# The ids of a one-hot embedding lookup stored once per partition, with a longer warm-up

## The chip, the cores and the metric

The kernel runs on one core of a Trainium2 chip. The metric is the device time of one launch in microseconds (us). The core has a matmul engine (TensorE, PE in the profile, its weight loads PEld), VectorE (DVE), ScalarE (ACT), GpSimd (POOL) and SyncE (SP), and 16 DMA engines that bring data from DRAM into the on-chip memory of 128 partitions (SBUF). Matmul results go to PSUM. The engines run on their own and meet at semaphores.

## The reference

For 512 samples, 32 features are looked up in 32 tables of 128-wide rows. All pairs of the 32 vectors are multiplied, and the 496 products go, with 16 dense inputs, through a tower of three layers:

```python
e = stack([tbl_f[ids[:, f]] for f in range(32)], axis=1)      # 512 x 32 x 128
dot = einsum('bnd,bmd->bnm', e, e)
z = dot[:, iu, ju]                                            # upper triangle, 496
h = concatenate([z, dense_ctx], axis=1)                       # 512 x 512
h = maximum(h @ W_top1 + b_top1, 0.0)
h = maximum(h @ W_top2 + b_top2, 0.0)
y = h @ W_top3                                                # 512 x 1
```

## The kernel before, in words

**Two ways to look up.** 14 small tables (at most 1,024 rows) are "hot": they are loaded whole, 512 KB each, and looked up on PE with one-hot matrices. The other 18 are "cold": GpSimd gathers their rows with 72 indirect DMAs (L296), three of which make a set, nine a block of 64 samples. There are 8 blocks, 0 to 7. PE turns each gathered tile (L544, a matmul with an identity, nine in a block) into the layout that the hot lookups have already, and ScalarE or VectorE copies it to `emb_t` (L312).

**Hot lookups.** They go in eight steps called duos, of 1, 2, 2, 2, 2, 2, 2 and 1 tables. For a duo, SyncE loads the ids of its tables, the same on all 128 partitions (`load_ids`, L231): 512 ids of 4 bytes for each table, so 256 KB for a duo of one and 512 KB for a duo of two. A table is cut in eight chunks of 128 rows. VectorE compares the ids with the row number that each partition stands for (L335) and so makes the one-hot matrix of a chunk, seven of the eight; ScalarE makes the eighth (L421, L424). ScalarE rounds the table to its `high` part (L411), VectorE subtracts to get `low` (L342), and PE multiplies both with the one-hot matrix (L561, L602). There are four one-hot buffers, and VectorE waits for PE to release one (`one_hot_used`).

In duos 0 and 1 the first four chunks are multiplied with `high` for all tables first, and then with `low`. The last table is looked up in two halves (L602), and after the first one the pair products begin.

**SyncE's queue at the start.** The transfers are issued in this order, one queue for all: row numbers of the gathers (`ids_firsts`), ids of duo 0, table 0, ids of duo 1, tables 1, 2, 3. Later ids wait until their buffer's compares are done, later tables until their buffer has been split. Two smaller loads and the compare numbers go out on ScalarE's queue.

**GpSimd.** After building the identity, it waits for the row numbers, which VectorE computes from `ids_firsts` (L327), and issues the 72 gathers in order. From block 4 on a set's gathers wait until the set four blocks earlier is transposed, as their buffer is the same.

**PE's order** is written out by hand: warm-up, duos 0 to 6 with some early transposes between them, half of duo 7, then for each block transposes (`transpose_block`), pair products (`gram_block`, L618) and for each pair of blocks the layers (L630, L647, L654). ScalarE (L469) and VectorE (L371) move the pair products. Near the end the order is: layer 1 of unit 1, transposes of block 6, gram of block 5, layer 2, gram of block 6, layer 3, layer 1 of unit 2, transposes of block 7, gram of block 7, layer 2, fill, layer 3, and the last unit.

**Warm-up.** `keep_busy(WARM_UP, ...)` at the head of PE's program multiplies the identity with itself (L526) into a part of PSUM that the first real product overwrites. It waits for the identity alone. Two stretches of fill later use the same line. A matmul of 32-bit floats is two instructions in the profile, so the 11 + 6 + 6 matmuls of L526 are 46 instructions.

On the host, the ids of the hot tables are laid out as one row, 14 x 512 numbers, and the load repeats that row for every partition:

```python
sp.dma_start(hot_id[j % 2][:, 0:n],
             hot_ids[:, DUO_AT[j] * n_batch:DUO_AT[j] * n_batch + n].broadcast_to([P, n])
             ).then_inc(hot_id_in[j % 2], 16)
```

Of the kernel before, what the change touches and what calls it, by code (L numbers as in the profile page):

```python
# [14 lines left out]
P = 128  # L15
# [9 lines left out]
DUO_AT = [sum(DUO_SIZES[:j]) for j in range(DUOS + 1)]  # L25
HOT = DUO_AT[DUOS]
# [24 lines left out]

SPREAD = 64

WARM_UP = 11

FILL = 6

# [30 lines left out]
def build_tower(nc, table, ids_firsts, hot_tables, hot_ids, row_numbers, dense_spread, w1, behind, w2,  # L88
                biases_w3, out):
    n_batch = out.shape[0]  # L90
# [10 lines left out]
    with ExitStack() as ctx:  # L101
        def sb(name, shape, dt=F32):
            return ctx.enter_context(nc.sbuf_tensor(name, shape, dt))
# [15 lines left out]
        hot_id = [sb(f"hot_id{w}", [P, 2 * n_batch], I32) for w in range(2)]  # L119
# [105 lines left out]
        @block.sync  # L225
        def _(sp):
            sp.dma_start(ids_firsts_sb[:], ids_firsts.rearrange("p (a n) -> p a n", a=2)).then_inc(ids_in, 16)

            def load_ids(j):
                n = DUO_SIZES[j] * n_batch  # L230
                sp.dma_start(hot_id[j % 2][:, 0:n],  # L231
                             hot_ids[:, DUO_AT[j] * n_batch:DUO_AT[j] * n_batch + n].broadcast_to([P, n])
                             ).then_inc(hot_id_in[j % 2], 16)

            def load_table(i):
                sp.dma_start(whole[i % WHOLES][:], hot_tables[i, :, :, :]).then_inc(table_in[i % WHOLES], 16)

            def next_ids(j):

                sp.wait_ge(one_hot_ready, LAST_CHUNK * (j - 1))  # L240
                sp.wait_ge(last_hot_ready, j - 1)
                load_ids(j)

            def next_tables(j):
                for i in range(max(DUO_AT[j], WHOLES), DUO_AT[j + 1]):

                    sp.wait_ge(low_ready, i - WHOLES + 1)
                    load_table(i)

            def place_parts():  # L250
                sp.wait_ge(dense_rounded, 1)
                sp.wait_ge(dense_split, 1)
                high_bits = spread_high[:].bitcast(F32)
                for which, order in ((0, (high_bits, high_bits, spread_low, spread_low)),
                                     (1, (high_bits, spread_low, high_bits, spread_low))):
                    for group, part in enumerate(order):
                        rows_of_group = parts_sb[group * n_dense:(group + 1) * n_dense, which, :]
                        sp.dma_start(rows_of_group.rearrange("r (b s) -> r b s", s=SPREAD), part[:, which, :]
                                     ).then_inc(parts_in, 16)

            load_ids(0)
            load_table(0)
            load_ids(1)
            for i in range(1, WHOLES):
                load_table(i)
            next_tables(2)
            for j in range(2, DUOS):
                next_ids(j)
                if j + 1 < DUOS:
                    next_tables(j + 1)  # L270
                if j + 2 == DUOS:
                    place_parts()
            sp.dma_start(w1_sb[:], w1.rearrange("p (c n) -> p c n", c=CHUNKS)).then_inc(weights_in, 16)
            sp.dma_start(w2_sb[:], w2.rearrange("(k p) n -> p k n", p=P)).then_inc(weights_in, 16)

            sp.dma_start(behind_sb[:], behind).then_inc(behind_in, 16)

            sp.wait_ge(y_ready, units)
            sp.dma_start(out.rearrange("b o -> o b"), y[:]).then_inc(stored, 16)
            sp.wait_ge(stored, 16)  # L280
# [242 lines left out]
        def _(pe):  # L523
            def keep_busy(steps, unused_ps):
                for _ in range(steps):
                    nc.tensor.matmul(unused_ps, identity[:], identity[:], start=True, stop=True)  # L526

            pe.wait_ge(identity_ready, 1)
            keep_busy(WARM_UP, h1_ps[:, 0, :])

# [234 lines left out]
```

## Time and profile before

| what | value |
|---|---|
| median of the runs shown | 123.85 us (122.95, 123.85, 124.66) |
| profiled execution, its own time | 123.2 us |
| its span, first to last instruction | 121.4 us |
| mean granted clock of TensorE | 0.986 |
| PE busy | 111.1 us, 92% of the span |
| VectorE busy | 90.9 us, 75% |
| ScalarE busy | 87.3 us, 72% |
| GpSimd busy | 77.6 us, 64% |
| DMA | 17.96 MB, mean 148 GB/s |

The profile is of one execution. Its span leaves out 1.8 us of the execution's own time that lie before the first and after the last instruction. Times inside a trace are counted from the span's start. A busy PE says little by itself, since matmuls overlap; the chain of waits, followed back from the last instruction, says who held up the end. The granted clock is the share of its full speed at which TensorE was allowed to run: 1.00 is 2.4 GHz, 0.50 is 1.2 GHz.

### The profile page before, as it was taken

Reading aid. Unit: us, or ns where it says so; the run is one execution under the profiler, and the core shown is the slowest. Engines: PE = TensorE matmul, PEld = TensorE weight load, DVE = VectorE, ACT = ScalarE, POOL = GpSimd, SP = SyncE. Lnnn points to the kernel's source line nnn. Section 1 sums busy time; section 2 is a strip of 40 time slices with the busy share of each in tenths; the row PEclk is TensorE's granted clock in tenths of the full one; section 3 lists DMA queues with packets and bytes.
Section 4 is the critical chain, followed back from the end, with each engine's and each line's share of the span. In section 5 each row is a group of like instructions: output and inputs, shape, how many; then the busy total and the mean of one; then the engine's idle time right before and its main releaser. Section 6 shows DMA issues by size and latency. Waiting matters only on the chain.

```text
span 121.4 us, 3882 instructions
## 1 busy us (share of the span) xinstructions
PE 111.1 (92%) x1606; PEld 94.5 (78%) x1606; DVE 90.9 (75%) x216; ACT 87.3 (72%) x210; POOL 77.6 (64%) x78
## 2 busy tenths in 40 slices
PE   4939998999999999999999899999999979797993
PEld 4926765778888888888897798989798859696990
DVE  3077979999999997979906699994999498729001
ACT  4055997395895979979596889866998599368322
POOL 2777788868777787778777677777767774000000
PEclk9997799999999999999999999999999999999999
DMA  2899967896979879699412122221212122000000
GB/s 65 255 396 396 324 189 279 212 381 151 313 258 259 338 177 297 124 225 367 117 43 69 45 69 50 57 57 49 69 45 65 51 62 59 0 5 0 0 0 1
DMA packets 8035, 17.96 MB, mean 148 GB/s; under 512 B 3153, under 2 KB 3921, under 8 KB 7890
## 3 DMA queue, kind: packets, MB, share of 16 engines
q1 hardware_dynamic: 5282, 12.93, 32.4%
q0 software_dynamic: 2304, 4.72, 14.7%
q8 instruction: 12, 0.20, 0.7%
q10 hardware_dynamic: 432, 0.07, 0.3%
q14 instruction: 5, 0.04, 0.1%
HBM read 17.45 MB, written 0.00 MB: 144 GB/s over the span
## 4 chain that ended last, share of the span: by engine, by line
PE 80%; ACT 8%; DMA 5%; issue 3%; DVE 2%; SPq 1%; DVEq 0%; ACTq 0%
PE hidden_ps L561 23%; PE gram_ps L561 17%; PE gram_ps L618 10%; PE hidden_ps L630 10%; PE turned L544 7%; ACT pairs L469 5%; DMA whole<-hot_tables_dram 5%; PE turned L630 3%; PE hidden_ps L602 2%; PE hidden_ps L647 2%; PE gram_ps L602 2%; PE gram_ps L696 1%; PE hidden_ps L654 1%; PE hidden_ps L526 1%; DVE one_hot L335 1%
## 5 line engine op out<-in xcount | busy, mean ns | idle before, releaser
L296 POOL DMA_INDIRECT rows<-table_dram,row_idx x72 | 76.9, 1068 | 23.5 <-issue 21.3
L335 DVE TENSOR_SCALAR one_hot<-hot_id,numbers_sb 128x1024 fp32r<-128x1024 int32 (+1 forms) x56 | 35.3, 685 | 4.5 <-DMA hot_id<-hot_ids_dram 3.0
L371 DVE COPY_PREDICATED pairs<-behind_sb,gram_ps 32x64 f32<-32x64 int32 x128 | 28.8, 225 | 9.1 <-ACT pairs L469 7.4
L469 ACT COPY pairs<-gram_ps 32x64 f32<-32x64 f32 x128 | 26.0, 203 | 6.6 <-PE gram_ps L618 4.8
L411 ACT CAST high<-whole 128x1024 fp32r<-128x1024 f32 x14 | 14.3, 1049 | 13.3 <-DMA whole<-hot_tables_dram 6.2
L342 DVE TENSOR_TENSOR low<-whole,high 128x1024 fp32r<-128x1024 f32 x14 | 17.0, 1217 | 2.2 <-ACT high L411 2.1
L561 PE MATMUL hidden_ps<-one_hot,high 128*128 128x512 f32 x49 | 16.4, 415 | 2.0 <-ACT high L411 2.0
L561 PE MATMUL hidden_ps<-one_hot,low 128*128 128x512 f32 x49 | 16.4, 416 | 0.1
L618 PE MATMUL gram_ps<-emb_t 128*32 128x32 f32 x1024 | 13.8, 199 | 2.2 <-ACT emb_t L312 1.0
L618 PEld LDWEIGHTS gram_ps<-emb_t 128*32 128x32 f32 x1024 | 11.5, 109 | 5.0 <-issue 3.2
L561 PE MATMUL gram_ps<-one_hot,high 128*128 128x512 f32 x42 | 12.8, 397 | 0.5 <-DVE one_hot L335 0.5
L561 PEld LDWEIGHTS hidden_ps<-one_hot,high 128*128 128x128 f32 x49 | 9.2, 196 | 4.8 <-DVE one_hot L335 2.7
L561 PE MATMUL gram_ps<-one_hot,low 128*128 128x512 f32 x42 | 12.8, 394 | 0.0
L630 PE MATMUL hidden_ps<-pairs,w_sb 128*128 128x128 f32 x96 | 12.5, 282 | 0.1
L630 PEld LDWEIGHTS hidden_ps<-pairs,w_sb 128*128 128x128 f32 x96 | 11.7, 192 | 0.7 <-issue 0.6
L312 ACT COPY emb_t<-turned 128x384 f32<-128x384 f32 x12 | 10.2, 901 | 2.0 <-PE turned L544 2.0
L561 PEld LDWEIGHTS hidden_ps<-one_hot,low 128*128 128x128 f32 x49 | 9.7, 199 | 2.5 <-issue 0.5
L544 PE MATMUL turned<-identity,rows 128*128 128x128 f32 x72 | 9.9, 275 | 0.0
L312 DVE COPY emb_t<-turned 128x384 f32<-128x384 f32 x12 | 9.2, 840 | 0.9 <-PE turned L544 0.8
L561 PEld LDWEIGHTS gram_ps<-one_hot,high 128*128 128x128 f32 x42 | 7.7, 188 | 2.8 <-DVE one_hot L335 1.4
L526 PE MATMUL hidden_ps<-identity 128*128 128x128 f32 x46 | 8.1, 348 | 1.6 <-POOL identity L286 1.5
L561 PEld LDWEIGHTS gram_ps<-one_hot,low 128*128 128x128 f32 x42 | 7.7, 188 | 2.1 <-issue 0.6
(66 smaller groups left out, 122.9 us busy)
## 6 DMA issues: line engine op xcount, KB each, us to landing
whole<-hot_tables_dram SPq DMA_DIRECT2D x14, 512.0 KB, 5.8
hot_id<-hot_ids_dram SPq DMA_DIRECT2D x6, 512.0 KB, 4.6
rows<-table_dram,row_idx POOLq DMA_INDIRECT x72, 3.6
w_sb<-w_dram SPq DMA_DIRECT2D x1, 1024.0 KB, 7.1
hot_id<-hot_ids_dram SPq DMA_DIRECT2D x2, 256.0 KB, 4.7
w_sb<-w_dram SPq DMA_DIRECT2D x1, 512.0 KB, 9.1
parts_sb<-spread_high SPq DMA_DIRECT2D x4, 32.0 KB
parts_sb<-spread_low SPq DMA_DIRECT2D x4, 32.0 KB
```

The lines of the kernel that those rows point to most:

```text
L296: pool.indirect_dma_start(rows[:, place * GATHERS + k, :], None, table, bass.IndirectOffsetOnAxis(row_idx[:, u * GATHERS + k:u * GATHERS + ...
L312: return copy(emb_t[:, u * BLOCK:(u + 1) * BLOCK, first:first + SET * PER_GATHER].rearrange("p s f -> p f s"), turned[z % TURNED][:, 0:SET ...
L335: nc.vector.tensor_scalar(one_hot_of(j, c, n), hot_id[j % 2][:, 0:n], numbers_sb[:, c:c + 1], None, ALU.is_equal).then_inc(one_hot_ready, 1)
L342: nc.vector.tensor_tensor(low[i % 4][:], whole[i % WHOLES][:], high[i % 4][:].bitcast(F32), ALU.subtract).then_inc(low_ready, 1)
L371: last = nc.vector.copy_predicated(dst, mask.broadcast_to([QUAD, CHUNKS, GROUPS]), src)
L411: nc.scalar.copy(high[i % 4][:], whole[i % WHOLES][:]).then_inc(high_ready, 1)
L469: last = nc.scalar.copy(dst, src)
L526: nc.tensor.matmul(unused_ps, identity[:], identity[:], start=True, stop=True)
L544: last = nc.tensor.transpose(turned[z % TURNED][:, k * PER_GATHER:(k + 1) * PER_GATHER, :], rows[:, place * GATHERS + n * SET + k, :], ide ...
L561: return nc.tensor.matmul(sums[t], part[tables[t] % 4][:, c, :], hot[:, t, :], start=first, stop=last)
L618: last = nc.tensor.matmul(gram[u % 2][s * QUAD:(s + 1) * QUAD, g, :], x, x, start=True, stop=True)
L630: nc.tensor.matmul(sums[m], w1_sb[:, c, columns], pairs[:, c, samples], start=(c == 0 and (m == 0 or tile_done is not None)), stop=False, ...
```

## The change

The host writes the row of hot ids 128 times, so that `hot_ids` in DRAM has one row of 28,672 bytes per partition, and the load takes a slice of that array in place of a broadcast. The number of warm-up matmuls goes from 11 to 14.

```diff
-WARM_UP = 11
+WARM_UP = 14
...
             def load_ids(j):
                 n = DUO_SIZES[j] * n_batch
-                sp.dma_start(hot_id[j % 2][:, 0:n],
-                             hot_ids[:, DUO_AT[j] * n_batch:DUO_AT[j] * n_batch + n].broadcast_to([P, n])
+                sp.dma_start(hot_id[j % 2][:, 0:n], hot_ids[:, DUO_AT[j] * n_batch:DUO_AT[j] * n_batch + n]
                              ).then_inc(hot_id_in[j % 2], 16)
...
-        "hot_ids_dram": np.ascontiguousarray(a["ids"][:, hot].T).reshape(1, HOT * n_batch),
+        "hot_ids_dram": np.tile(a["ids"][:, hot].T.reshape(1, HOT * n_batch), (P, 1)),
```

## Rows read from the trace of the kernel before

**Rows 1.** The page's part 4: shares of the chain that ended last.

```profile
PE 80%; ACT 8%; DMA 5%; issue 3%; DVE 2%; SPq 1%; DVEq 0%; ACTq 0%
```

**Rows 2.** That chain in order of time, to 50 us: start us, us, what.

```profile
1.67 5.63 DMA whole<-hot_tables_dram
...
20.97 2.11 PE gram_ps L561 x8
```

**Rows 3.** Timeline of PE: start us, us, instructions, [idle before and its releaser].

```profile
8.58 1.17 PE L561 MATMUL hidden_ps<-one_hot,high 128*128 128x512 f32 x4 [2.00 <-ACT high L411]
```

**Rows 4.** Windows of line L526: stretch, us, PE busy (x), PEld busy (x), PEclk, DMA, GB/s.

```profile
1.50:6.60 5.10, 5.06 (x22) 4.77 (x22) 1.00 0.74 233
109.50:111.10 1.60, 1.50 (x12) 1.37 (x12) 1.00 0.00 0
```

**Rows 5.** Windows of all engines; third number from the end: granted clock.

```profile
10.30:13.70 3.40, 3.40 (x10) 2.61 (x9) 3.25 (x6) 2.54 (x3) 2.48 (x4) 0.52 1.06 374
14.00:15.00 1.00, 1.00 (x6) 0.81 (x5) 1.00 (x2) 0.97 (x2) 0.87 (x1) 1.00 0.83 291
```

**Rows 6.** Timeline of VectorE, 4 to 25 us.

```profile
5.99 1.67 DVE L335 TENSOR_SCALAR one_hot<-hot_id,numbers_sb 128x512 fp32r<-128x512 int32 x4 [2.98 <-DMA hot_id<-hot_ids_dram]
...
10.35 4.40 DVE L335 TENSOR_SCALAR one_hot<-hot_id,numbers_sb 128x512 fp32r<-128x512 int32 x7 [0.66 <-PE hidden_ps L561]
14.67 2.35 DVE L342 TENSOR_TENSOR low<-whole,high 128x1024 fp32r<-128x1024 f32 x2
17.67 1.45 DVE L335 TENSOR_SCALAR one_hot<-hot_id,numbers_sb 128x1024 fp32r<-128x1024 int32 x2 [0.65 <-PE gram_ps L561]
...
22.18 2.73 DVE L335 TENSOR_SCALAR one_hot<-hot_id,numbers_sb 128x1024 fp32r<-128x1024 int32 x4
```

**Rows 7.** DMA issues at 1.2, 1.7, 15.9, 28.2 (median us to landing); landings, waits.

```profile
hot_id<-hot_ids_dram SPq DMA_DIRECT2D x1, 256.0 KB, 4.7
...
whole<-hot_tables_dram SPq DMA_DIRECT2D x1, 512.0 KB, 5.6
...
whole<-hot_tables_dram SPq DMA_DIRECT2D x1, 512.0 KB, 3.7
...
hot_id<-hot_ids_dram SPq DMA_DIRECT2D x1, 512.0 KB, 4.7
...
DMA to landing us min/median/max: 4.2/4.7/7.0
...
DMA to landing us min/median/max: 3.7/5.8/9.9
...
DVE one_hot L335 <- DMA hot_id<-hot_ids_dram: 3.0, 1, 3.0
```

**Rows 8.** GpSimd: timeline (a subtraction of VectorE's with it); groups before, after 60 us.

```profile
3.29 1.10 POOL L296 DMA_INDIRECT rows<-table_dram,row_idx  x1 [1.83 <-DVE row_idx L327]
...
28.07 1.21 DVE L342 TENSOR_TENSOR low<-whole,high 128x1024 fp32r<-128x1024 f32 x1
...
28.60 1.49 POOL L296 DMA_INDIRECT rows<-table_dram,row_idx  x1 [0.30 <-issue]
...
L296 POOL DMA_INDIRECT rows<-table_dram,row_idx x39 | 45.8, 1174 | 13.4 <-issue 11.6 <-DVE row_idx L327 1.8
L296 POOL DMA_INDIRECT rows<-table_dram,row_idx x34 | 32.2, 946 | 10.4 <-issue 10.1 <-PE turned L544 0.3
```

**Rows 9.** A gather near the end: GpSimd's timeline, and its landing.

```profile
89.67 0.94 POOL L296 DMA_INDIRECT rows<-table_dram,row_idx  x1 [0.30 <-issue]
...
rows<-table_dram,row_idx POOLq DMA_INDIRECT x1, 3.0
```

**Rows 10.** Timeline of PE: transposes of blocks 5 and 6; 92.7 to 93 alone.

```profile
84.45 1.15 PE L544 MATMUL turned<-identity,rows 128*128 128x128 f32 x9
...
91.97 1.27 PE L544 MATMUL turned<-identity,rows 128*128 128x128 f32 x9
...
92.70 0.55 PE L544 MATMUL turned<-identity,rows 128*128 128x128 f32 x3
```

## The prediction, made before the changed kernel had run

> **What bounds the kernel now.** I read the shares of the chain of waits first: TensorE (PE) holds 80% of it, DMA 5% [rows 1]. The chain in order of time says where those 5% lie: at the very start, where the first hot table takes 5.63 us from its issue at 1.67, and from 20.97 us on matmuls follow each other almost without a break [rows 2]. So what is won or lost before 20.97 us moves the whole look-up phase, unless something that does not hang on PE holds it back later. The change touches only that start: the ids (the first transfer on the queue ahead of that table) and the warm-up.
>
> PE's timeline shows the gap that the warm-up leaves: its last 22 instructions end at 6.58 and the first look-up starts at 8.58, 2.00 us idle, released by ScalarE's rounding of the first table [rows 3, 4]. In the windows table the granted clock is 0.52 on average from 10.30 to 13.70, against 1.00 at 14.00 to 15.00 [rows 5]: the lower level, 1.2 GHz, for most of 3.4 us, after PE had stood still for 2 us and then worked for 1.7 us with small breaks.
>
> **The three added warm-up matmuls.** The warm-up is 22 instructions for 11 matmuls, two each, so 6 are added. At the start the 22 take 5.06 us, 0.230 each; the same line at 109.50 us takes 1.50 for 12, 0.125 each [rows 4]. The column of the clock prints 1.00 for both, but the spacing says that the start ran at the lower level. The Trainium skill, "TensorE: Matmul & The Clock Gate", section "Part 1: The HAM clock gate (the "warmup" mystery)", calls the throttled clock the default; by the spacing the trace agrees, whatever the column prints. Price: 6 x 0.230 = 1.38, so the warm-up ends at 6.58 + 1.38 = 7.96 (7.33 if these six run at the higher level). The first look-up starts at 8.58 anyway, so they lie wholly in idle time: 0 on the path. Their cover is the wait for the first table; if that were 0.62 us shorter, they would be what PE waits for.
>
> What they may bring is that the gap shrinks from 2.00 to about 0.6 and the clock does not fall. The worth of that is not half of 3.4 us, because VectorE paces that stage. Its compares of 10.35 to 14.75 (three of 512 columns, four of 1024) take 4.40 us; undisturbed ones take 1.67 / 4 = 0.42 and 2.73 / 4 = 0.68, which makes 3 x 0.42 + 4 x 0.68 = 3.98 [rows 6]. They stretched by 0.42 because each waits for a matmul to free a one-hot buffer. Behind them come two subtractions (14.67 to 17.02) and the compare at 17.67, which PE needs. So the clock is worth 0.42 of the chain. Bounds: 0 if it falls all the same; 1.7 (half of 3.4) if PE paced the stage alone.
>
> **The ids without the broadcast.** Bytes, number of transfers and instructions stay: two 256 KB and six 512 KB loads, each with 128 destination rows, on the same queue in the same order. SyncE issues as many as before, and no wait is added. Only the source addresses differ: 128 rows, 28,672 bytes apart (14 x 512 x 4, from the code), in place of one row read 128 times. No row shows such a source. The nearest: after a quiet queue a broadcast load of 512 KB lands 4.7 us after issue (4.2 the shortest of eight), and a table of the same size after 3.7 [rows 7]. That is 0.5 to 1.0 us for 512 KB, an estimate of 0.25 to 0.5 for the 256 KB of the first ids (4.7 us now). I take 0.4, which the first table behind them on the queue can gain too. Ends: the table's 5.6 falls to 3.7, the shortest of all tables (a gain of 1.9), or the first ids take 7.0, the longest that any ids took (a loss of 2.3) [rows 7]. The Trainium skill, "DMA: Bandwidth & Descriptors", section "Rules for kernel authors", sees a fault in a zero-stride source only where its outermost dimension is under 16 copies. Here there are 128 both ways; by that rule this term is 0 and the sum at the start 0.42. No row decides it.
>
> The later ids are covered: VectorE waited for ids once, 3.0 us for the first [rows 7], and never after. If that cover were gone, up to 1.0 each would show there.
>
> **Sum at the start.** 0.42 + 0.4 = 0.8 us earlier at 17.67, and so at 20.97.
>
> **What is late next.** I followed this gain to the end and asked which stage does not start from PE. GpSimd's 72 gathers do not: they begin at 3.29, when the row numbers are known, and follow each other with nothing but issue time between them [rows 8]. The ids_firsts load ahead of them is first on the queue and is not changed. The gather issued at 89.67 lands 3.0 us later, at 92.67 [rows 9]. PE's block of nine transposes at 91.97 needs it for its last three, and those start at 92.70; the block takes 1.27 against 1.15 in the block before [rows 10]. PE arrives there with no slack, and already loses 0.12. If PE comes 0.8 earlier, it stands 0.8 longer at that gather. From 92.67 to the end the work (gram block 5, ScalarE's moves, layers, block 7) starts from these transposes and runs as before. So the 0.8 is lost there: 0 at the end.
>
> The gather chain has its own unknown. Before 60 us a gather takes 1174 ns on average, after it 946: 39 x 0.228 = 8.9 us of stretch. It comes beside VectorE's subtractions: the one at 28.07 to 29.28 stands beside a gather of 1.49 [rows 8]. VectorE's work stays and only shifts by up to 0.8, so at most a subtraction or so more or fewer meets a gather: 1.49 - 0.94 = 0.55 either way. I take 0 and keep both ends.
>
> Result for the profiled execution: span 121.4, its own time 123.2, both unchanged. It lies 0.65 under the median of the runs shown, 123.85 (122.95 to 124.66). Its PE meets the gather with no time to spare; a run in which the start went worse comes later by that much, and an earlier start repairs just this. So I put the median of the changed kernel at 123.2. That the slower runs owe their time to the start is an assumption: only one execution has a trace.
>
> **Rivals.**
> 1. The gathers give way. If the shift spares GpSimd a stretch (0.55), or gathers land sooner with less traffic, the start's gain comes through: 123.2 - 0.8 = 122.4. For: the landing at 89.67 took 3.0, which varies. Against: GpSimd stands on no wait that the change shortens.
> 2. Slower: the new source is worse than the broadcast. Place: the first ids, ahead of the first table. Price: 7.0 in place of 4.7 moves that table by 2.3, and PE has no slack, so 123.2 + 2.3 = 125.5 (125.1 if the clock still gives 0.42). It decides from a first table that lands over 0.42 later than now. For: 128 far rows in place of one. Against: the tables, which too come from 128 different places (next to each other, though), do best of all [rows 7]. The Trainium skill, "DMA: Bandwidth & Descriptors", section "Latency and other measured facts", reports slow copies where rows lie a large power of two apart (512 KiB and up), and full rate once 4 KiB are added to such a pitch. 28,672 bytes are seven times 4 KiB; by that rule nothing is lost. No run here shows either.
> 3. The change doesn't do what it says: the clock falls all the same, as PE still breaks off between the first look-ups, and the broadcast cost nothing. Then it is the kernel before: 123.85.
>
> **How the numbers follow.** Forecast (start earlier, gathers hold the end) 0.5; rival 1 0.2; rival 2 0.12; rival 3 0.18. The likeliest gives 123.2 (by itself 122.65 to 123.75, the 0.55 either way). Low end: rival 1, 122.4, less 0.1 as it can reach a little further: 122.3. High end: rival 3 with the scatter of the runs shown (124.66) and the near half of rival 2: 124.5. 2% of 123.85 is 2.5 us, which is also about what a measurement of this kernel can tell from no change. Faster than 121.37 needs more than rival 1 gives: 0.04. Slower than 126.33 needs more than rival 2's bound or rival 2 on top of a late run: 0.05. Within: 0.91.
>
> **What would show it.** Warm-up: 28 instructions ending at 7.3 to 8.0. Clock: 1.00 from 10.30 to 13.70, and the seven compares at about 4.0. First table landing at about 6.9, first look-up at about 8.2. Compare of 17.67 at about 16.9. Then the sign of the whole argument: PE's transposes of block 6 wait visibly (0.5 to 0.9 us) for a gather that still lands near 92.7, and the 28.7 us behind it as before. I would be wrong if that wait is absent and the end comes earlier by what the start won, or if the first table lands later than 7.3.

## The result and the profile after

The changed kernel takes 122.27 us (median of 20 runs, 121.91 to 124.39) against 123.55 before (20 runs, 122.64 to 124.66). The ratio is 0.991, with a 95% interval of 0.9892 to 0.9927: 1.28 us less by the medians, within the 2% band. Medians are of all executions; ratios leave out those that lie more than 1.5% above the fastest of their kernel. The profiled execution has a span of 120.3 us against 121.4.

PE's timeline of the changed kernel, at the start:

```profile
1.52 5.62 PE L525 MATMUL hidden_ps<-identity 128*128 128x128 f32 x28 [1.52 <-POOL identity L285]
7.21 1.15 PE L560 MATMUL hidden_ps<-one_hot,high 128*128 128x512 f32 x4
...
21.26 0.70 PE L560 MATMUL hidden_ps<-one_hot,high 128*128 128x512 f32 x2
```

The first look-up starts at 7.21 instead of 8.58 [rows 3], 1.37 earlier, and no idle time is printed ahead of it any more: the warm-up ends at 7.14. VectorE's timeline:

```profile
4.54 1.67 DVE L334 TENSOR_SCALAR one_hot<-hot_id,numbers_sb 128x512 fp32r<-128x512 int32 x4 [1.48 <-DMA hot_id<-hot_ids_dram]
...
8.98 3.96 DVE L334 TENSOR_SCALAR one_hot<-hot_id,numbers_sb 128x512 fp32r<-128x512 int32 x7 [0.66 <-PE hidden_ps L560]
12.86 2.35 DVE L341 TENSOR_TENSOR low<-whole,high 128x1024 fp32r<-128x1024 f32 x2
15.86 1.46 DVE L334 TENSOR_SCALAR one_hot<-hot_id,numbers_sb 128x1024 fp32r<-128x1024 int32 x2 [0.65 <-PE gram_ps L560]
```

The seven compares begin 1.37 earlier and take 3.96 instead of 4.40 [rows 6], so 1.81 is won when the subtractions start. It is 1.81 on PE too: the first look-up of the next step starts at 21.26, and in the kernel before at 23.07:

```profile
23.07 0.70 PE L561 MATMUL hidden_ps<-one_hot,high 128*128 128x512 f32 x2
```

The window of all engines (third number from the end: granted clock) shows what goes with the quicker compares:

```profile
10.30:13.70 3.40, 3.40 (x14) 2.09 (x12) 3.40 (x5) 3.27 (x4) 2.48 (x4) 1.00 1.03 382
```

1.00 where it was 0.52 [rows 5]; over the compares themselves, 8.98 to 12.94, it is 1.00 as well. Where the 1.37 come from, the DMA issues at 1.2 and 1.7 us show, and the landings of all eight id loads behind them:

```profile
hot_id<-hot_ids_dram SPq DMA_DIRECT2D x1, 256.0 KB, 3.2
...
whole<-hot_tables_dram SPq DMA_DIRECT2D x1, 512.0 KB, 4.3
...
DMA to landing us min/median/max: 2.8/3.8/5.0
```

The first ids land 1.5 us sooner after issue (4.7 before), the first table 1.3 (5.6), and the ids on the whole 0.9 by the median [rows 7]. SyncE's queue moves as many packets as before, 5,282 in both traces, so the number of packets is not the cause.

**Where 0.7 of the 1.81 went.** PE's timeline of the changed kernel, later on:

```profile
64.95 1.20 PE L543 MATMUL turned<-identity,rows 128*128 128x128 f32 x9
...
67.78 1.14 PE L617 MATMUL gram_ps<-emb_t 128*32 128x32 f32 x80 [1.06 <-issue]
...
78.22 1.17 PE L543 MATMUL turned<-identity,rows 128*128 128x128 f32 x9
...
90.63 0.84 PE L543 MATMUL turned<-identity,rows 128*128 128x128 f32 x6
...
91.70 0.55 PE L543 MATMUL turned<-identity,rows 128*128 128x128 f32 x3 [0.23 <-DMA rows<-table_dram,row_idx]
...
103.20 1.17 PE L543 MATMUL turned<-identity,rows 128*128 128x128 f32 x9
```

and the same places in the kernel before, except for block 6, which [rows 10] have:

```profile
66.75 1.20 PE L544 MATMUL turned<-identity,rows 128*128 128x128 f32 x9
...
69.03 1.10 PE L618 MATMUL gram_ps<-emb_t 128*32 128x32 f32 x74 [0.46 <-issue]
...
79.63 1.17 PE L544 MATMUL turned<-identity,rows 128*128 128x128 f32 x9
...
104.32 1.17 PE L544 MATMUL turned<-identity,rows 128*128 128x128 f32 x9
```

The lead is 1.80 at block 3 and 1.41 at block 4. Between them PE stands for 1.06 instead of 0.46 inside a block's products, with no releaser that the profile shows; the program has no wait inside that loop. This stall scatters from profile to profile, whenever the start comes: none in e1, 0.28 in e9, 1.01 in e2, 1.06 in e6 (a start later than before), 1.25 in e11. So it is not shown that the change lengthens it. At block 6 the lead is 1.34 for the first transposes and 1.00 for the last three (92.70 to 91.70), which now visibly wait for a gather. Block 7 begins 1.12 earlier and the end comes 1.1 earlier. The gather itself, on GpSimd, with the groups before 60 us:

```profile
89.14 0.94 POOL L295 DMA_INDIRECT rows<-table_dram,row_idx  x1 [0.30 <-issue]
...
rows<-table_dram,row_idx POOLq DMA_INDIRECT x1, 2.5
...
L295 POOL DMA_INDIRECT rows<-table_dram,row_idx x39 | 45.2, 1159 | 13.5 <-issue 11.6 <-DVE row_idx L326 1.9
```

It is issued 0.53 earlier (89.67 before, [rows 9]) and lands after 2.5 instead of 3.0, at 91.64. The first 39 gathers take 45.2 instead of 45.8 [rows 8], which accounts for the 0.53; behind them both kernels issue a gather about every 1.25 us. The chain that ended last, followed back, now runs through that gather and those ahead of it, where the kernel before had no GpSimd in it [rows 1]:

```profile
PE 70%; ACT 8%; DVE 6%; POOL 6%; issue 5%; DMA 2%; POOLq 1%; DVEq 0%
```

### The profile page after: what moved, and what is told of

The parts are those of the page before. It is cut to its first block, busy times and chain, and to the rows that moved or that the text cites. A ratio compares the mean times of both kernels' runs of the same rounds, so it can differ in the third digit from the quotient of the medians.

```text
span 120.3 us, 3894 instructions
## 1 busy us (share of the span) xinstructions
PE 110.7 (92%) x1612; PEld 93.5 (78%) x1612; DVE 90.7 (75%) x216; ACT 87.5 (73%) x210; POOL 77.0 (64%) x78
## 3 DMA queue, kind: packets, MB, share of 16 engines
q1 hardware_dynamic: 5282, 12.93, 30.4%
## 4 chain that ended last, share of the span: by engine, by line
PE 70%; ACT 8%; DVE 6%; POOL 6%; issue 5%; DMA 2%; POOLq 1%; DVEq 0%
PE hidden_ps L560 20%; PE gram_ps L560 16%; PE gram_ps L617 7%; PE hidden_ps L629 6%; PE hidden_ps L525 6%; POOL rows L295 5%; ACT pairs L468 5%; PE turned L543 5%; DVE one_hot L334 4%; PE turned L629 3%; DMA rows<-table_dram,row_idx 2%; DVE low L341 2%; PE hidden_ps L601 2%; PE gram_ps L601 2%; PE gram_ps L695 1%
## 5 line engine op out<-in xcount | busy, mean ns | idle before, releaser
L560 PE MATMUL hidden_ps<-one_hot,high 128*128 128x512 f32 x49 | 15.8, 402 | 0.1
L560 PE MATMUL hidden_ps<-one_hot,low 128*128 128x512 f32 x49 | 15.4, 393 | 0.1
L560 PEld LDWEIGHTS hidden_ps<-one_hot,low 128*128 128x128 f32 x49 | 9.1, 188 | 2.3 <-issue 0.5
L525 PE MATMUL hidden_ps<-identity 128*128 128x128 f32 x52 | 8.7, 340 | 1.5 <-POOL identity L285 1.5
```

Source lines behind the costliest of these rows:

```text
L560: return nc.tensor.matmul(sums[t], part[tables[t] % 4][:, c, :], hot[:, t, :], start=first, stop=last)
```

## The experiments

All are timed against the kernel before on the same chip; it took 123.44 beside e1 to e4, 123.51 beside e5 to e8 and 123.57 beside e9 to e12. Each has one profiled execution.

### Each half alone: e1 and e2

```diff
# e1: kernel before            # e2: changed kernel
-WARM_UP = 11                  -WARM_UP = 14
+WARM_UP = 14                  +WARM_UP = 11
```

> The kernel before with 14 warm-up matmuls; the ids are still broadcast. Theory (the source of the ids made the start earlier, the warm-up only guards the clock): first table lands as before, about 7.3 us; the clock stays at 1.00 from 10.3 to 13.7, VectorE's seven compares take 4.0 instead of 4.4, so the start is 0.4 us earlier, and the gathers let little of that through: 123.1 to 123.5, against 123.55 before. Rival (the warm-up brings most of the 1.28 us): 122.2 to 122.6.

> The changed kernel with 11 warm-up matmuls. Theory: the first table lands at about 5.9 us as in the changed kernel, the first look-up starts at 7.1 to 7.2, the gap on PE shrinks from 2.0 to about 0.6 by the earlier table alone; most of the gain stays, 122.2 to 122.7. Rival (the warm-up brings it): the clock falls again and it is within 0.4 us of before, 123.1 to 123.5.

e1: 123.44 (ratio 0.9976, 0.9945 to 1.0008), no difference. e2: 122.18 (0.9904, 0.9871 to 0.9936), as the changed kernel. So the rows bring the gain and the warm-up alone brings none that can be measured (the interval leaves room for up to 0.7 us, more than the 0.42 that the prediction gave the clock). In the profiled execution of e1 the clock was not as I expected. PE's timeline and window:

```profile
8.67 1.80 PE L561 MATMUL hidden_ps<-one_hot,high 128*128 128x512 f32 x4 [1.86 <-ACT high L411]
...
9.00:12.00 3.00, 3.00 (x9) 2.29 (x8) 1.84 (x3) 1.82 (x3) 2.54 (x2) 0.50 1.03 388
```

The warm-up ended at 6.81, as part of it ran at the higher level, the gap stayed at 1.86, and the clock fell again. That execution is not the usual one: its mean granted clock is 0.985, as in 3 of e1's 12 executions, and the other 9 have 1.00, against 6 of 23 of the kernel before beside it. So the longer warm-up may well hold the clock more often; yet those 9 take 123.31 in the median, 0.1 less than before. (A mean of 1.00 can hide a start at the lower level, as e12 shows below.) In e2 the first table closed the gap from the other side, with 11 matmuls:

```profile
7.24 1.16 PE L560 MATMUL hidden_ps<-one_hot,high 128*128 128x512 f32 x4 [0.66 <-ACT high L410]
```

### Which ids: e5 and e6

```diff
-                sp.dma_start(hot_id[j % 2][:, 0:n], hot_ids[:, DUO_AT[j] * n_batch:DUO_AT[j] * n_batch + n]
-                             ).then_inc(hot_id_in[j % 2], 16)
+                at = DUO_AT[j] * n_batch
# e5
+                part = hot_ids[:, at:at + n] if j == 0 else hot_row[:, at:at + n].broadcast_to([P, n])
# e6
+                part = hot_ids[:, at:at + n] if j > 0 else hot_row[:, at:at + n].broadcast_to([P, n])
+                sp.dma_start(hot_id[j % 2][:, 0:n], part).then_inc(hot_id_in[j % 2], 16)
...
```

> The changed kernel, but only the ids of duo 0 come from one row per partition; the ids of duos 1 to 7 are broadcast from one row again. Theory A (the gain at the start is the first ids' transfer, which lies ahead of the first table): first ids land 3.2 us after issue, first table at about 6.0, PE's first look-up at about 7.2, time 122.1 to 122.5. Theory B (every broadcast on the queue takes its share, the ids of duo 1 above all, as tables 1 to 3 lie behind them): first look-up as in A, but tables 1 to 3 land over 0.5 us later than in the changed kernel (8.7, 10.4, 11.7) and the time is 122.7 to 123.1.

> The reverse: the ids of duo 0 are broadcast, those of duos 1 to 7 come from one row per partition; 14 warm-up matmuls. Theory A: first ids land 4.7 us after issue, first table at about 7.2, first look-up at about 8.5, the clock may fall; time 123.1 to 123.6, as e1. Theory B: 122.5 to 123.0.

e5: 122.57 (0.9936, 0.9906 to 0.9965). Its first look-up starts at 7.14, but then PE waits for table 2, which lies behind the broadcast ids of duo 1:

```profile
13.61 1.89 PE L561 MATMUL gram_ps<-one_hot,high 128*128 128x512 f32 x7 [1.40 <-ACT high L411]
```

The second ids took 7.1 from issue to landing there (5.0 in the changed kernel), and ScalarE could round the next two tables at 10.53 and 12.51 instead of 8.75 and 10.39. So both theories hold in part: the first ids set the start (A), the second ones delay the tables behind them (B). The time lies between theirs, 0.07 above A's range and 0.13 below B's, and its interval overlaps that of the changed kernel. e6: 124.1 (1.0049, 1.0015 to 1.0082), slower than before, which neither theory had. Its first ids and first look-up:

```profile
hot_id<-hot_row_dram SPq DMA_DIRECT2D x1, 256.0 KB, 5.3
...
9.25 0.94 PE L561 MATMUL hidden_ps<-one_hot,high 128*128 128x512 f32 x3 [1.90 <-ACT high L411]
```

The broadcast of the first ids took 5.3 there against 4.7 in the kernel before and in e1. The profiled execution is the slowest of e6's ten (124.78), and the first ids from separate rows scatter as much, 3.1 to 3.7 in seven profiles; so the 0.6 need not come from the later ids' layout. The granted clock goes with the time in e6: the six executions with a mean of about 0.985 take 123.93 to 124.78, the four with 1.00 take 123.33 to 123.86.

In the profiles that show the landings the two sources do not overlap. The first ids land after 4.6 to 5.3 us where they are broadcast (before, e1, e3, e6) and after 2.9 to 3.7 where they are not, and the first table after 5.6 to 6.3 and 4.1 to 5.0.

### What is slow about the broadcast: e7 and e11

```diff
# e7: rows of a duo packed
+                at = DUO_AT[j] * n_batch * P
+                sp.dma_start(hot_id[j % 2][:, 0:n], hot_ids[:, at:at + n * P].rearrange("o (p n) -> (o p) n", p=P)
...
# e11: first ids alone
+                if j == 0:
+                    part = bass.AP(first_ids.tensor, 0, [[64, P], [1, n]])
...
```

> The changed kernel, but in DRAM the 128 rows of a duo lie next to each other (2 or 4 KB apart), as the rows of a table do, in place of 28 KB apart. If the pitch costs anything, the first ids land earlier than 3.2 us after issue and the start moves by up to 0.5 us; theory: it costs nothing, first ids 3.0 to 3.4, time 122.0 to 122.5.

> The changed kernel, but the first ids are read from rows 256 bytes apart that overlap (each partition reads 2 KB of a repeating list, so duo 0 compares with shifted ids). If the broadcast was slow because all partitions read the very same 2 KB, this is as fast as separate rows: first ids 3.0 to 3.4 us after issue, first look-up at 7.2 to 7.5, 122.1 to 122.6. If it was slow because all read the same few tens of KB, it stays as with the broadcast: 4.5 to 5.3, first look-up at 8.5 or later, 123.1 to 123.8.

e7: 122.65 (0.9938, 0.9908 to 0.9969); the first ids land after 2.9 us, against 3.2. The time is 0.15 above the range that I gave, but the interval overlaps that of the changed kernel: the pitch, 28 KB or 2, makes no difference that shows. The Trainium skill, "DMA: Bandwidth & Descriptors", section "Latency and other measured facts", reports slow copies where the row pitch is a large power of two, from 512 KiB on; the two pitches here are far from that, and neither was slow. e11: 122.32 (0.9906, 0.9878 to 0.9933), and

```profile
hot_id<-first_ids_dram SPq DMA_DIRECT2D x1, 256.0 KB, 3.0
...
7.97 1.17 PE L562 MATMUL hidden_ps<-one_hot,high 128*128 128x512 f32 x4 [1.31 <-ACT high L412]
```

Rows that overlap, 256 bytes apart and all within 35 KB, land as soon as separate ones. So the cost was in reading the very same 2 KB 128 times, not in a crowded neighbourhood; what in that is slow stays open. The second half of my expectation failed: the first look-up came at 7.97, not at 7.2 to 7.5, as the first table landed only after 5.0 us. So ids that land early do not by themselves make the table behind them as early as in the changed kernel (4.3); why it was late in this execution is not known, and the time shows nothing of it.

### The cover of the warm-up: e10

```diff
-WARM_UP = 14
+WARM_UP = 20
```

> The changed kernel with 20 warm-up matmuls, 12 more instructions. Theory (in the changed kernel the warm-up ends just as the first look-up could start, so every one more delays PE): 12 x 0.107 (higher level) to 12 x 0.213 (lower) later, 1.3 to 2.6 us on the first look-up, of which two fifths or more reach the end as VectorE and PE both wait: 122.9 to 124.3. Rival (the warm-up is still covered): 122.1 to 122.4.

123.38 (1.0003, 0.997 to 1.0035), inside the theory's range: the whole gain is gone, so in the changed kernel added warm-ups are no longer free. Its profiled execution is the fastest of the ten (122.54), so it shows only part of the loss. There the 40 instructions ended at 8.08, about 0.16 each, so a good part of them ran at the higher level, and the first look-up came 0.62 later:

```profile
1.52 6.56 PE L525 MATMUL hidden_ps<-identity 128*128 128x128 f32 x40 [1.52 <-POOL identity L285]
7.83 1.18 PE L560 MATMUL hidden_ps<-one_hot,high 128*128 128x512 f32 x4
```

Even 14 can hold PE up: in e7's profile they ran to 7.78 and the first look-up came at 7.51, though ScalarE had rounded the table by 6.89.

### Do the gathers hold the end? e3, e4, e9

```diff
# e3 (before), e4 (changed)
-            for u in range(blocks):
+            for u in range(blocks - 2):
...
-                    pe.wait_ge(gathered[place * SETS + n], 16 * SET * (u // ROW_BLOCKS + 1))
+                    pe.wait_ge(gathered[place * SETS + n], 16 * SET * ((u if u < blocks - 2 else u - ROW_BLOCKS) // ROW_BLOCKS + 1))
...
# e9 (changed)
             pool.wait_ge(rows_known, 1)
+            nc.gpsimd.memset(idle[:], 0.0)      # 128 x 640
```

> The kernel before without the gathers of blocks 6 and 7; PE transposes the rows of blocks 2 and 3 again in their place, so these two blocks' cold rows are the wrong samples' and nothing waits for late gathers. Theory (in the kernel before PE just meets the gather of block 6): about 0.1 us faster than before, 123.3 to 123.6. Rival (the gathers hold up the kernel before in most runs): 0.5 us or more faster, under 123.0.

> The changed kernel, with the same part left out as in e3 (blocks 6 and 7 get the rows of blocks 2 and 3). Theory (the start is 1.8 us earlier and the gather of block 6 takes back about 0.5 of it): 0.4 to 0.6 us faster than the changed kernel, 121.6 to 121.9. Rival (the 1.3 us that PE has won at block 6 is all there is, the gather wait is given back later): within 0.15 us of the changed kernel, 122.1 to 122.4.

> The changed kernel with one more fill of a scratch tile (128x640) on GpSimd between the row numbers and the first gather, about 0.8 to 1.0 us, so that all 72 gathers come later by that much. Theory (in the changed kernel PE already waits for the gather of block 6, 0.5 us): PE waits about 1.3 there, and the time rises by 0.6 to 1.0 us, to 122.9 to 123.3. Rival (the end follows PE's start, and the gathers have some slack or their delay is caught up): under 0.3 us, 122.2 to 122.5.

e3: 122.82 (0.9945, 0.991 to 0.998). e4: 121.18 (0.9706, 0.9653 to 0.976). e3 lies in its rival's range, e4 below both of its ranges. Both gained more than the wait that they take away, and the profile says that they took away something else too. Pair products of blocks 5 and 6, changed kernel:

```profile
92.18 1.83 PE L617 MATMUL gram_ps<-emb_t 128*32 128x32 f32 x128
...
95.93 1.86 PE L617 MATMUL gram_ps<-emb_t 128*32 128x32 f32 x128
```

and e4:

```profile
90.20 1.17 PE L543 MATMUL turned<-identity,rows 128*128 128x128 f32 x9
...
91.30 1.30 PE L617 MATMUL gram_ps<-emb_t 128*32 128x32 f32 x128
...
94.51 1.30 PE L617 MATMUL gram_ps<-emb_t 128*32 128x32 f32 x128
...
101.53 1.17 PE L543 MATMUL turned<-identity,rows 128*128 128x128 f32 x9
```

Two blocks of products are 1.09 us less busy. e4's executions scatter widely (119.49 to 122.17), so I go by the spans: 118.6 against 120.3, 1.7 less. Of that, 0.43 is won ahead of block 6, 0.45 between the transposes of block 6 and the products behind them (1.10 instead of 1.55 from start to start), where the gather's wait was, and 0.79 from there to block 7. So e3 and e4 price the gathers' presence, of which the wait is a part. They do show the start's gain without a late gather in the way: e4's transposes of block 3 begin 1.73 before e3's, those of block 7 still 1.86, and the spans (120.5 and 118.6) differ by 1.9, close to the 1.81 of the start.

e9's fill took 0.63 us, less than planned, and the first gather came at 3.91 instead of 3.35. By the gather of block 6 only 0.19 of that was left (issued at 89.33 against 89.14), as the gathers before it were shorter. It takes 122.9 (0.9935, 0.9897 to 0.9972), 0.6 above the changed kernel, with overlapping intervals. PE's wait in its profile, whose span is 0.7 longer:

```profile
91.91 0.55 PE L545 MATMUL turned<-identity,rows 128*128 128x128 f32 x3 [0.68 <-DMA rows<-table_dram,row_idx]
```

0.68 against 0.23. But PE came there earlier too, and its last three transposes started only 0.21 later, so the gather explains 0.2 of e9's 0.7; another 0.39 is a stall without a shown releaser inside layer 3. e9's time alone therefore proves little. The profiles together do show that the gather binds PE once it is this early. In e2 and e7 it waits there as well:

```profile
91.78 0.55 PE L543 MATMUL turned<-identity,rows 128*128 128x128 f32 x3 [0.20 <-DMA rows<-table_dram,row_idx]
...
91.65 0.55 PE L544 MATMUL turned<-identity,rows 128*128 128x128 f32 x3 [0.69 <-DMA rows<-table_dram,row_idx]
```

In these four (e9, e2, e7, the changed kernel) the transposes of block 6 begin at 90.12 to 90.73, and the last three always 2.56 to 2.61 us after the gather's issue (89.33, 89.21, 89.04, 89.14). Where PE comes later (e5 at 91.20, e11 at 91.44) no wait is printed.

### Working past the wait: e8 and e12

```diff
-            transpose_block(6)
+            transpose_sets([18, 19])
             gram_block(5)
+            transpose_sets([20])
             layer2(1)
# e12: the same, and WARM_UP = 11
```

> The changed kernel with the last three transposes of block 6 moved behind the pair products of block 5 on PE, so that PE works while that gather lands. Theory (PE's wait of 0.5 us there is lost time and the work behind it moves up): 0.3 to 0.5 us faster than the changed kernel, 121.7 to 122.0. Rival (the time is given back at ScalarE or at block 7's gather): within 0.15 us, 122.1 to 122.4.

> Rows per partition, the 11 warm-up matmuls of before, and the last transposes of block 6 behind the pair products of block 5 (as e8). Theory (14 warm-ups hold PE by 0.3 us in some executions, and the late set spares a wait): 0.2 to 0.5 us faster than the changed kernel, 121.8 to 122.1. Rival (both are given back at ScalarE): within 0.15 us, 122.1 to 122.4.

e8: 122.1 (0.988, 0.9838 to 0.9921). e12: 121.87 (0.9863, 0.9817 to 0.9909), the lowest median of all kernels that compute the whole; neither interval lies clear of the changed kernel's (0.9892 to 0.9927), so neither theory is shown by its time. In e8's profile PE no longer waits at the gather, but loses time two steps later:

```profile
91.16 0.84 PE L543 MATMUL turned<-identity,rows 128*128 128x128 f32 x6
...
99.45 0.27 PE L653 MATMUL hidden_ps<-h,biases_w_sb 128*1 128x128 f32 x1 [0.60 <-issue]
...
103.72 1.17 PE L543 MATMUL turned<-identity,rows 128*128 128x128 f32 x9
```

From block 6 to block 7 it takes 12.56, the changed kernel 103.20 - 90.63 = 12.57. e12 had no such gap in its profile and took 12.17:

```profile
7.28 2.05 PE L560 MATMUL hidden_ps<-one_hot,high 128*128 128x512 f32 x4 [0.69 <-ACT high L410]
...
91.12 0.84 PE L543 MATMUL turned<-identity,rows 128*128 128x128 f32 x6
...
103.29 1.17 PE L543 MATMUL turned<-identity,rows 128*128 128x128 f32 x9
```

But its first row shows four look-ups in 2.05 instead of 1.15: by the spacing this execution was at the lower level there, which that of e2, with the same 11 warm-ups and the same start, was not, although the clock's column prints 1.00 for both. It cost 0.9: VectorE's subtractions start at 13.81 in e12 and at 12.90 in e2. e12's six executions fall in two groups, 121.40 to 121.48 and 122.25 to 122.38, and the profiled one is of the slower; whether the clock divides them is not shown. So three more warm-ups may still help the clock in some executions; no run shows what decides.

## Why the prediction was right and where it was wrong

**Right: a small gain, inside the 2%.** The 122.27 lies 0.03 under the low end of 122.3; by the ratio, 0.991 of the 123.85 that I started from, it would be 122.7. That it came so near is luck in part, as the forecast had 0.8 won at the start and nothing at the end, and the runs show 1.81 and 1.1. The step with the gap and the clock held too: the clock stayed at 1.00 and the compares took 3.96, 0.44 less against 0.42 forecast. But it was the earlier table that closed the gap, not the warm-up (e1, e2), and the warm-up was covered by 0.07 us where I had counted on 0.62 less 0.4.

**Wrong in size: the ids without the broadcast.** The step was "an estimate of 0.25 to 0.5 for the 256 KB of the first ids", 0.4 taken; the start gained 1.37 through the first table. I had compared 512 KB broadcast (4.7) with a table (3.7) and halved the difference with the bytes. It does not go with the bytes: the broadcast cost the first 256 KB 1.5 us, the 512 KB loads 0.7 by their medians (4.6 and 3.9). The far bound, a gain of 1.9 from the shortest table, held it. The rule of the Trainium skill, "DMA: Bandwidth & Descriptors", section "Rules for kernel authors", faults a broadcast only where fewer than 16 copies are outermost, and so would have put 0. The measurement decides: 128 copies lost 1.5 us here.

**Wrong: "So the 0.8 is lost there: 0 at the end."** The gather of block 6 was the right place, and PE now waits there visibly. But the gather did not stay at 92.67: it came 1.03 earlier, 0.53 by its issue and 0.5 by its landing. So PE lost 0.34 there, not all of its lead. That was rival 1, "the gathers give way", which I had at 0.2. The earlier issue is the 0.6 us by which the gathers before 60 us were shorter (45.8 to 45.2), the size of the 0.55 that I had allowed either way and set to 0. It is not simply VectorE's lead: in e6, with a start later than before's, that gather was issued at 89.19, in e11 at 88.66, in e8 at 89.65. Why these scatter, and why a gather lands after 2.5 or 3.0, stays open.

**Not foreseen:** PE's stall without a shown releaser. In these two profiles it took 0.39 of the lead, as much as the gather; as it scatters over the runs, this is not shown to be the change's doing.

**The number.** 123.2 from an unchanged profiled execution left only the distance to the median (0.65) as a gain; the measured one is 1.28, and its nearest case was rival 1 with 122.4, though that let only the 0.8 through. That later runs of before owed their time to the start was not tested.

Rival 2, slower rows, fell: 3.2 instead of 4.7, and e7 and e11 are as fast. Rival 3 fell too: 19 of 20 executions have a mean granted clock of 1.00, and the broadcast did cost something.

## What to carry to other kernels

Many partitions that read the very same DRAM bytes at the head of a queue can cost more than their bytes, and everything behind them on that queue starts later; copies of the data, even overlapping ones, took that away. A resource on which a gain should end is itself an execution with a scatter: one landing time of one trace is no fixed wall. A profile shows one execution: ask first whether its time and its clock are those of most. And a warm-up that fills a wait must be measured again when that wait shrinks.

## What the runs showed of the hardware

- The broadcast load of 2 KB for each of 128 partitions took 4.6 to 5.3 us to land as the first of the ids (4.7 before), from separate rows 3.1 to 3.7 (3.2 in the changed kernel), packed 2.9 (e7), overlapping 3.0 (e11).
- 128 products of 32 columns took 1.83 to 1.86 us while GpSimd gathered (blocks 5 and 6 of the changed kernel); without gathers they took 1.30 in e4, 1.30 and 1.61 in e3, and 1.29 for block 7 of the changed kernel, behind the last gather. What they share was not tried.
- Whether the clock stood at its upper level at the first look-ups differed between executions with the same 11 warm-up matmuls and the same gap of 0.66 to 0.69 us (by the spacing; e2: 1.16 for four look-ups, e12: 2.05).
